# Slot numbers of the expert lists kept in SBUF as bf16, and the expert of each tile counted on VectorE

**Profiler page.** How to read it: one execution, slowest core, us unless ns; L and a number is a source line. 1 busy time by engine, 2 the same in 40 slices (tenths; PEclk the granted TensorE clock), 3 DMA queues, 4 the chain that set the end, 5 groups by cost and what they waited for, 6 DMA issues and landing times. The chain is left out here.

```text
span 2932.2 us, 63657 instructions
## 1 busy us (share of the span) xinstructions
PE 2224.2 (76%) x10753; PEld 1880.8 (64%) x10754; DVE 1807.8 (62%) x4852; ACT 649.5 (22%) x2612; POOL 1877.4 (64%) x1912
## 2 busy tenths in 40 slices
PE   3588778888778878778788788888855578999920
PEld 2477666676667766666666667667645358989920
DVE  6666666666666666666666666666668742222258
ACT  1311111111111111111111111111111234555532
POOL 2277777777777777777777777777753244545533
PEclk9877887877887778887887887787875589999965
DMA  4255555555555555555555555555541056333356
GB/s 147 88 142 137 135 134 136 135 135 135 135 134 135 136 133 136 138 135 134 135 136 135 134 135 137 134 134 135 137 134 63 25 189 186 104 100 106 104 165 206
DMA packets 298513, 386.43 MB, mean 132 GB/s; under 512 B 104451, under 2 KB 235883, under 8 KB 298475
## 3 DMA queue, kind: packets, MB, share of 16 engines
q0 software_dynamic: 87744, 243.02, 31.9%
q10 hardware_dynamic: 84912, 75.49, 10.5%
q1 hardware_dynamic: 125818, 67.52, 8.2%
HBM read 351.08 MB, written 33.93 MB: 131 GB/s over the span
## 5 line engine op out<-in xcount | busy, mean ns | idle before, releaser
L552 POOL DMA_INDIRECT ring<-z_table,idx_ring x1612 | 1552.1, 963 | 495.5 <-issue 452.2
L738 PE MATMUL psMb<-msg,xs 128*128 128x260 f32 x3608 | 1203.1, 491 | 259.9 <-DVE msg L649 258.2
L738 PEld LDWEIGHTS psMb<-msg,xs 128*128 128x128 f32 x3608 | 828.0, 241 | 433.8 <-issue 267.0
L727 PEld LDWEIGHTS psEb<-nodes,xs 128*128 128x128 f32 x3608 | 562.0, 227 | 260.2 <-issue 226.1
L727 PE MATMUL psEb<-nodes,xs 128*128 x3608 | 528.0, 274 | 156.6 <-DVE xs L607 153.8
L649 DVE TENSOR_TENSOR msg<-ring,psPb 128x1024 f32<-128x1024 f32 x451 | 545.7, 1210 | 0.0
L621 DVE TENSOR_TENSOR earg<-es_edge,psEb 128x16 f32<-128x16 f32 x451 | 76.5, 170 | 609.2 <-ACT es_edge L699 602.7
L699 ACT COPY es_edge<-ring 128x16 f32 x451 | 91.9, 204 | 1494.8 <-SPq L523 1321.9
L613 DVE TENSOR_TENSOR xs<-iota_f,psPb 128x512 f32<-128x512 f32 x451 | 306.2, 679 | 1.4 <-ACT psPb L708 0.2
L607 DVE TENSOR_SCALAR xs<-dst_bc,iota_p 128x512 f32<-128x512 bf16 x451 | 231.1, 513 | 39.9 <-issue 21.0
L1227 DVE COPY xT<-psXd 128x256 f32<-128x256 f32 x108 | 45.8, 424 | 317.6 <-PE psXd L1161 317.6
(11 more groups left out here) (204 smaller groups left out, 1445.9 us busy)
## 6 DMA issues: line engine op xcount, KB each, us to landing
dst_bc<-dst_rows ACTq DMA_DIRECT2D x451, 128.0 KB
ring<-z_table,idx_ring POOLq DMA_INDIRECT x1612
w_all<-in_L_ffn_w_dram SPq DMA_DIRECT2D x32, 512.0 KB, 5.4
b_sb<-in_L_ffn_b_dram ACTq DMA_DIRECT2D x108, 128.0 KB, 3.0
got<-pair_rows SPq DMA_DIRECT2D x48, 256.0 KB, 2.9
xs<-in_x_dram SPq DMA_DIRECT2D x6, 1536.0 KB, 13.9
idx_ring<-src_idx SPq DMA_DIRECT2D x403, 2.0 KB
z_table<-z_out SPq DMA_DIRECT2D x49, 130.0 KB, 1.8
```

The costliest lines, as they stand in the source:

```text
L552: nc.gpsimd.indirect_dma_start(ring[:, s, c, :], None, z_table, bass.IndirectOffsetOnAxis(ap=idx_ring[:, s, c:c + 1], axis=0)).then_inc(b_ ...
L727: last = nc.tensor.matmul(dest_of(s)[:, c * SH:(c + 1) * SH], ST[:, s, c * P:(c + 1) * P], nodes[:, bass.ds(tile, 1), :].rearrange("p o c ...
L738: last = nc.tensor.matmul(psM[s % 2][:, 0:ROW], S[:, s, c, :], msg[:, s, c, :], start=c == 0, stop=c == G - 1)
```

**Old kernel.**

- Time, median of 3 runs (lowest to highest): 2933.89 us (2924.97 to 2982.24)
- The profiled execution's own time: 2933.89 us
- Its span in the trace: 2932.2 us
- PE (TensorE matmul) busy: 2224.2 us, 76%
- POOL (GpSimd) busy: 1877.4 us, 64%
- DVE (VectorE) busy: 1807.8 us, 62%
- ACT (ScalarE) busy: 649.5 us, 22%
- Mean granted TensorE clock: 0.802 of full speed

**Computes.**

```
x = x + gnn(layernorm(x), W, a_src, a_dst, src, dst)      # attention over 206,250 edges, 4 heads
n = layernorm(x)                                          # 6250 x 256
logits = n @ gate_w + gate_b                              # 6250 x 16
vals, idx = top_k(logits, 2);  w = softmax(vals)
h = relu(einsum('bsh,ehf->bsef', n, w1) + b1)             # 16 experts, 256 -> 512
e = einsum('bsef,efh->bseh', h, w2) + b2                  # 512 -> 256
y = n + sum over the two chosen experts of w * e[idx]
x = x + layernorm(y) * gamma + beta
```

**Patch.** The slot numbers for the masks are written to an SBUF tile in bf16 (`slot_h`) in place of a float32 area of PSUM. The count for `tile_expert` is no longer prepared by three VectorE steps ahead of the slots and summed by a TensorE matmul; two VectorE steps on one partition, over 116 x 16 elements, make it behind the sections of the lists.

```diff
-            own_end = sb(ctx, "own_end", [EXPERTS, EXPERTS + 1])
-            past = sb(ctx, "past", [EXPERTS, TILES])
+            past = sb(ctx, "past", [1, TILES, EXPERTS], BF16)
+            past_sum = sb(ctx, "past_sum", [1, TILES])
+            slot_h = sb(ctx, "slot_h", [P, TOP, 2, NT], BF16)
...
-            slot_ps = psT[1][:, 0:TOP * 2 * NT].rearrange("p (k a t) -> p k a t", k=TOP, a=2)
...
-                pe.wait_ge(c_past, 1)
-                nc.tensor.matmul(psR[0][0:1, 0:TILES], ones[0:EXPERTS, 0:1], past[:, :], start=True, stop=True).then_inc(c_past_ps, 1)
...
-                step(nc.vector.tensor_tensor(own_end[:, 1:], tiles_f[0:EXPERTS, 1, :], ident[0:EXPERTS, 0:EXPERTS], ALU.mult))
-                step(nc.vector.tensor_reduce(own_end[:, 0:1], own_end[:, 1:], AX.X, ALU.add))
-                nc.vector.tensor_scalar(past[:, :], iota_f[0:EXPERTS, 0:TILES], own_end[:, 0:1], None, ALU.is_ge).then_inc(c_past, 1)
...
-                    nc.vector.tensor_copy(slot_ps[:, k, :, :], slot_i[:, 1:3, :]).then_inc(c_slot, 1)
+                    nc.vector.tensor_copy(slot_h[:, k, :, :], slot_i[:, 1:3, :]).then_inc(c_slot, 1)
...
                     nc.vector.tensor_tensor(high[:, n % LR, 0:hi - lo, 2, :], over(iota_h[:, 0:TILES].unsqueeze(1), tall),
-                                            over(slot_ps[:, k, 1, lo:hi].unsqueeze(2), tall), ALU.is_equal).then_inc(c_eq, 1)
+                                            over(slot_h[:, k, 1, lo:hi].unsqueeze(2), tall), ALU.is_equal).then_inc(c_eq, 1)
                     nc.vector.tensor_tensor(low[:, n % LR, 0:hi - lo, :], over(iota_h[:, :].unsqueeze(1), flat),
-                                            over(slot_ps[:, k, 0, lo:hi].unsqueeze(2), flat), ALU.is_equal).then_inc(c_low, 1)
-
-                dve.wait_ge(c_past_ps, 1)
-                step(nc.vector.tensor_scalar(tile_expert[:, :], psR[0][0:1, 0:TILES], float(EXPERTS - 1), None, ALU.min))
+                                            over(slot_h[:, k, 0, lo:hi].unsqueeze(2), flat), ALU.is_equal).then_inc(c_low, 1)
+
+                long = [1, TILES, EXPERTS]
+                step(nc.vector.tensor_tensor(past[:, :, :], over(iota_f[0:1, 0:TILES].unsqueeze(2), long),
+                                             over(tiles_f[0:1, 1, :].unsqueeze(1), long), ALU.is_ge))
+                step(nc.vector.tensor_reduce(past_sum[:, :], past[:, :, :], AX.X, ALU.add))
+                step(nc.vector.tensor_scalar(tile_expert[:, :], past_sum[:, :], float(EXPERTS - 1), None, ALU.min))
```

More of the change, by code:

```diff
@@ L753, in gnn_moe_kernel @@
         c_x = [sem(f"c_x{i}") for i in range(3)]
-        c_past = sem("c_past"); c_past_ps = sem("c_past_ps")
         c_by_part = sem("c_by_part"); c_listed = sem("c_listed")
```

**Forecast.** The prediction took TensorE to hold the list section; 0.6 us from removed steps plus 1.1 us from the first compare gave 1.7 us off 2933.9 us, so 2932 us, with a range of 2919 to 2947 us.

**Effect.** Change in run time: +0.61%.

| | before | after |
|---|---|---|
| Time, median of 6 runs each | 2924.6 us | 2943.69 us |
| Ratio, 95% interval | | 1.0061 [1.0041, 1.0081] |
| Span of the profiled execution | 2932.2 us | 2943.7 us |
| First mask compare to first copy of row numbers | 39.09 us | 55.66 us |

A forecast was written before the change was run, and what follows sets the result against it.

The forecast's parts named there:

- What bounds the lists: List section, 2330.60 to 2357.90 us: TensorE holds it, busy 23.41 of 27.30 us; VectorE waits 7.40 us for it.
- At half the time the first compare would give 1.1 us: First mask compare, 2.21 us, ahead of GpSimd's first multiply: bf16 slot numbers from SBUF assumed to halve it.
- Three short steps less, 0.59 us: VectorE's path ahead of the lists: three short steps removed, 0.59 us, from 2318.01 to 2318.60 us.
- The count behind the lists costs nothing: Behind the lists: two VectorE steps, 2.1 us each, some 4.4 us with the minimum, inside the 7.40 us wait.
- The sum: Whole kernel: 0.6 + 1.1 = 1.7 us gained, 0.06% of 2933.9 us; the stages around it untouched.
- the strongest way to the other side: Lists: compares' SBUF reads double GpSimd's six multiplies to about 42 us, adding some 15 us: 2949 us; no separate chance.
- no change beyond 2%: Whole kernel: time within 2% of before, chance 0.97; faster by over 2% 0.01, slower by over 2% 0.02.

**Why the prediction missed the direction.**

**The main cause.** The kernel became 0.6% slower because the mask compares now read both inputs from SBUF, and such an instruction and GpSimd's multiply, which works in SBUF too, run one after the other, never together. (The multiply reads and writes SBUF; no run separates the two.) From one section of the lists to the next it takes up to 7.75 us, where VectorE and GpSimd overlapped in 4.45 us before. The stretch from the first compare to the first row number grew from 39.09 to 55.66 us. With the slot numbers' move alone, and the count left on TensorE, it took 55.69 us and the kernel 1.0047 [1.0030, 1.0064] of before; with the slot numbers still in SBUF but the counting row in PSUM, 39.10 us and 0.9993 [0.9981, 1.0005]. With the slot numbers back in PSUM and only the count moved, it took 39.07 us. With both inputs still in SBUF but the multiplies taken off GpSimd, the high compare of the second section fell from 5.48 to 2.21 us (one run).

**What bounds the lists: right for the kernel before, and it changed.** I read that TensorE holds the lists (busy 23.41 of 27.30 us) and that VectorE has 7.40 us to spare at their end. That spare time covers a slower compare only once. The rounds of VectorE and GpSimd grew by 2.9 to 3.3 us each, TensorE began to wait 1.3 to 2.8 us ahead of each section after the first, and the last multiply, not TensorE's queue of work, came to set the end.

**"At half the time the first compare would give 1.1 us": wrong.** The first compare took 2.21 us before and 2.21 us after, and 2.21 us again with both inputs in SBUF as float32. The 1.1 us were an assumption without a row behind it. The Trainium skill, page "VectorE: DVE Perf Modes", section "Mode 2×_1P — pack two bf16 into one 32-bit read", lets a two-input instruction take two 16-bit values at a time only where neighbouring elements are one step apart. Here each slot number is repeated along the inner dimension; the trace, with its 2.21 us for any type, agrees that nothing is gained, and no run here shows a compare without the repetition.

**Three short steps less, 0.59 us: right.** From TensorE's results (start of the first copy of `psN`) to the first compare the traces have 15.17 us before and 14.50 us after, 0.67 us less.

**The count behind the lists costs nothing: right, its size off.** I gave it 4.4 us; it took 7.3 us from the start of its first step. That first step took 4.97 us in place of 2.1, of which some 3 us were waiting for GpSimd's last multiply; with the slot numbers back in PSUM and only the count moved, the step took 3.13 us. In both kernels VectorE still waited for TensorE behind the count, 0.84 and 2.17 us.

**The step that failed.** The sum (0.6 + 1.1 = 1.7 us gained) had no term for the compares and GpSimd's multiply reading SBUF at once. That was named as the strongest way to the other side, left out of the sum, and priced at some 15 us, 2949 us; it measured 16.57 us in the list stretch, and less the 0.67 us gained ahead that is 15.9 us, 0.54% of 2924.6 us, inside the measured interval of 0.41 to 0.81%. That the price came so close is partly luck. It was made by doubling the multiply from 3.48 us, six times, about 42 us, with VectorE left free; in the runs both engines were held up, a round added the two compares and the multiply to 7.75 us, and the last multiply ended 44.80 us after the first compare began. It should have been the forecast, for the trace of before has the behaviour in it, in the same stage and some 120 us earlier, where GpSimd scales and adds large tiles. The timeline of VectorE in the kernel before, and that of GpSimd in the same 20 us:

```profile
2200.99 5.26 DVE L172 TENSOR_SCALAR mean<-mean 128x12 f32<-128x12 f32 x1
2206.28 0.17 DVE L173 TENSOR_TENSOR ln_tmp<-stats_c,mean 128x12 f32<-128x12 f32 x1
2206.49 6.50 DVE L174 TENSOR_TENSOR ln_tmp<-ln_tmp 128x12 f32<-128x12 f32 x1
```

```profile
2195.59 10.63 POOL L833 TENSOR_TENSOR acc<-acc,rden 128x3072 f32<-128x3072 f32 x2
2206.30 6.67 POOL L841 TENSOR_TENSOR xs<-xs,acc 128x3072 f32<-128x3072 f32 x1
```

Twelve elements per partition with two SBUF inputs took 0.17 us in one row and 6.50 us in the next. The short one began as GpSimd's second multiply had just ended (2206.22 us) and its addition had yet to begin (2206.30); the long one ends at 2212.99 us, GpSimd's addition at 2212.97. The compares of the lists in the same trace stood beside GpSimd's multiply and kept their length, and one of their inputs came from PSUM. That PSUM operand, which looked like an oddity to be cleaned up, was what let the two engines overlap. The Trainium skill, page "SBUF — State Buffer", section "Who interferes with whom", says that a VectorE instruction with two SBUF inputs contends with a GpSimd instruction that reads SBUF, the later one fully waiting. The runs agree: the compare's 2.2 us became 5.48 us beside the multiply with two SBUF inputs, and stayed 2.20 us with one.

**Time and chances.** The forecast of no change beyond 2% held, and 2943.69 us lies in the range of 2919 to 2947 us, but near its upper end and for a reason outside the sum; 2932 us, the likeliest case, was wrong in its direction.

**What to carry to other kernels.**

Before moving an operand of a VectorE instruction from PSUM to SBUF, look at what GpSimd does at that time: here the move cost the overlap of the two engines in six sections, 16.6 us, and bought nothing. When an instruction of a few elements takes microseconds in a trace, compare its end with the ends on the other engine; equal ends are a sign that one waits for the other, and a run with one of them taken away settles it. And where a new wait enters a loop, price the whole round, not the spare time at the loop's end.

**What the runs showed of the hardware that was not expected.**

The turns kept one order: after two compares in a row, the multiply that had been waiting went ahead of VectorE's next instruction with two SBUF inputs every time. That is the next high compare, five times in each of the three kernels whose compares had two SBUF inputs beside GpSimd's multiply, and the count's first step in the two of them that had it. The high compare waited about 3 us each time from the second section on, the low compare never (2.41 us, or 2.15 in the short sections); the low compare is recorded 0.16 us ahead of the multiply. No run changed that order.

An instruction with its one input in PSUM was not held up: with the slot numbers' move alone, VectorE's step for `tile_expert` behind the last compare (from PSUM, 2363.70 us) took 0.26 us, as before the change, while GpSimd's last multiply ran on to 2366.72 us.

The length of a record holds the wait for the other engine: 5.59 us of GpSimd for 3.48 us of work, 5.48 us of VectorE for 2.21. Busy shares grew by it: VectorE's went from 1807.8 us to 1831.0 with the whole change, and of these 23.2 us some 19 are waiting (16.0 us in the high compares, 2.9 in the count's first step).

One row of the kernel before suggests the same wait for an instruction with a single SBUF input: the `TENSOR_SCALAR` of 128x12 float32 above took 5.26 us and ended within 0.03 us of GpSimd's second multiply (2206.22 us). It was not tested here which instructions with one input are held up.
